# One map of SBUF for both stages of a fused attention and feed-forward kernel, without the barrier between them

## What was changed

All tiles of both stages get fixed places in one map of SBUF, by regions, and each buffer of the second stage waits only for the last use of its own region. The loads of quantized rows, w1 and the row scales are issued beside the last phases of the last group. The ladder of the last three tiles runs in the first 30 steps of the second stage. The row scales go to HBM tile by tile instead of through a transpose on TensorE. At the start, the 18 constants are split in three sets (4, 12 and 2), of which ScalarE issues 4 and SyncE the rest, and VectorE alone computes the low parts of `W_in`, without GpSimd. VectorE's and GpSimd's part of a unit comes one slot after ScalarE's, and the ladder's later pieces one slot later.

```diff
-LAST_SLOT = 24 * NAG + 28
+NSLOT = 24 * NAG
+LADDER_STEPS = 30
...
+    SIZES = {"small": 3616, "win": 32768, "wdx": 32768 + 16640, "wout": 32768,
+             "stream": RS * 4 * SW, "tern": 8192, "mid": 23936, "z": 16640, "ladder": 24576}
+    start, fill = {}, {}
+    off = (nc.sbuf_base + 31) // 32 * 32
+    for reg, size in SIZES.items():
+        start[reg] = fill[reg] = off
+        off += size
...
+    W_hi, W_lo = [], []
+    for reg, n in (("win", "Win"), ("wdx", "WD"), ("wout", "Wout")):
+        W_hi.append(at(reg, n + "_hi", [128, 8 * H], BF16))
+        W_lo.append(at(reg, n + "_lo", [128, 8 * H], BF16))
+    X_hi = [at("wdx", f"X_hi{i}", [128, 8 * AWM], BF16) for i in range(2)]
...
+    for reg in SIZES:
+        if reg != "small":
+            fill[reg] = start[reg]
+    w1q = at("win", "w1q", [128, 8 * DH], F8)
+    w2q = at("wout", "w2q", [128, 32 * H], F8)
+    hact = at("wdx", "hact", [128, RING * GW])
+    r1qg = [at("stream", f"r1qg{i}", [128, 8 * RQW], BF16) for i in range(2)]
+    hpre = [at("stream", f"hpre{i}", [128, 2 * HW]) for i in range(2)]
+    sc_a = [at("stream", f"sc_a{i}", [128, 2 * GW]) for i in range(2)]
+    habs = [at("tern", f"habs{i}", [128, 2 * GW]) for i in range(2)]
+    rmax2 = at("tern", "rmax2", [128, 2 * GW])
+    rmax = at("tern", "rmax", [128, GW])
+    hq_b = [at("mid", "hq_b0", [128, 32 * GW], BF16), at("z", "hq_b1", [128, 32 * GW], BF16)]
...
+    def wait_stream_done(eng):
+        for item in STREAM[-RS:]:
+            wait_used(eng, *item)
+    def wait_attention(eng, ph):
+        eng.wait_ge(attn_mm, 24 * (NAG - 1) + 8 * (ph + 1))
+    def wait_ladder(eng):
+        eng.wait_ge(lad_v, LV * NT)
+        eng.wait_ge(lad_a, LA * NT)
+        eng.wait_ge(lad_g, LG * NT)
+        eng.wait_ge(r1_st, 16 * NT)
+        eng.wait_ge(r1q_st, 16 * (NT + 1))
...
+    def sp_consts_mid(sp):
+        for dst, src in ((s_idf, id_f32), (s_hsel, hsel), (s_qmask, qmask), (bbc, b_B_cols),
+                         (bgate, b_gate), (s_boutc, b_out_cols), (hsA[0], hs_init),
+                         (hsA[1], hs_init), (s_convw, convw), (s_convb, convb)):
+            sp.dma_start(out=dst[:], in_=src[:]).then_inc(c_mid, 16)
+        sp.dma_start(out=xtm[0:81, :], in_=C_ext[:]).then_inc(c_mid, 16)
+        sp.dma_start(out=CA[0:1, 0:AWM], in_=hs_init[1:2, :]).then_inc(c_mid, 16)
...
+            if n == RS:
+                sp_consts_mid(sp)
+            if n == PLACE["w", 1, 0]:
+                sp_consts_late(sp)
...
-        sp.nop().then_inc(stage_done, 1)
-    def sp_group_loads(sp, g):
+    def sp_group_r1q(sp, g):
         a0 = g * GW
         if g >= 2:
             sp.wait_ge(m1_mm, NP * (g - 1))
+        sp.wait_ge(r1q_st, 16 * (2 * g + 4))
...
+    def sp_group_dq(sp, g):
+        a0 = g * GW
         if g >= 2:
             sp.wait_ge(h_ev, NP * (g - 1))
+        sp.wait_ge(dq_st, 16 * (2 * g + 3))
...
     def sp_stage_c(sp):
-        sp.wait_ge(dq_mv, 1)
-        sp.dma_start(out=dq_hbm[:], in_=dqrow[:]).then_inc(dq_st, 16)
+        wait_stream_done(sp)
+        sp_group_r1q(sp, 0)
+        for i in range(4):
+            sp.wait_ge(tb_st[i], 16 * 2 * NU // 4)
+        wait_attention(sp, 0)
         for qd in range(4):
             d = w1q[:].rearrange("p (c t) -> p c t", c=8)[:, :, qd * 1024:(qd + 1) * 1024]
             sp.dma_start(out=d, in_=w1q_hbm[:, qd * 1024:(qd + 1) * 1024].rearrange(
                 "(c p) t -> p c t", p=128)).then_inc(w1_ld[qd], 16)
-            if qd == 0:
-                sp_group_loads(sp, 0)
-        sp_group_loads(sp, 1)
+        sp_group_r1q(sp, 1)
+        wait_attention(sp, 1)
+        sp.wait_ge(y_lo, 8 * NAG)
+        sp_group_dq(sp, 0)
+        sp_group_dq(sp, 1)
+        wait_attention(sp, 2)
...
+            if g2 == 0:
+                wait_ladder(sp)
...
     def pe_stage_b(pe):
-        pe.wait_ge(const_ld, 16 * NCONST)
-        for slot in range(8):
-            pe_chunk(pe, slot)
-            pe_fold_b(pe, slot)
-        mm = pe.nop()
-        mm.then_inc(gt_mm, 1)
+        pe_chunk(pe, 0)
+        pe.wait_ge(c_early, 16 * NEARLY)
+        for c in range(8):
+            pe_fold_b(pe, c)
+            if c in (1, 3, 5):
+                pe_chunk(pe, (c + 1) // 2)
+        pe.nop().then_inc(gt_mm, 1)
+        pe_chunk(pe, 4)
+        pe.wait_ge(c_mid, 16 * NMID)
         pe_fold_rest(pe)
         pe_gates(pe, "xo", 0)
...
     def pe_stage_c(pe):
-        pe.wait_ge(stage_done, 1)
-        pe.transpose(ps_t[0:NT, 0:128], dqcols[:], s_idf[:]).then_inc(dq_tr, 1)
+        pe.wait_ge(z_ev, 8 * NAG)
+        pe.wait_ge(gate_sg, 2 * (NPRE + NAG))
+        pe.wait_ge(gate_u, NPRE + NAG)
+        pe.wait_ge(fin_v, 2)
         for i in range(NP * (NG + 2)):
             L, p = divmod(i, NP)
             q, g2 = L - 1, L - 2
+            if tile_piece(NSLOT + i, 0) is not None:
+                pe_transposes(pe, tile_piece(NSLOT + i, 0))
+            if i == 2 * NP:
+                pe.wait_ge(lad_v, LV * NT)
...
-        v.wait_ge(const_ld, 16 * NCONST)
+        v.memset(q_b[:], 0.0).then_inc(pad_v, 1)
+        for h in range(2):
+            dve_lo_stream(v, "xo", 0, h)
+        for c in range(8):
+            dve_lo_weight(v, 0, c)
+        v.wait_ge(c_mid, 16 * NMID)
         v.tensor_scalar(s_qm127[:], s_qmask[:], 127.0, None, OP.mult).then_inc(setup_v, 1)
         v.wait_ge(setup_v, 5)
-        dve_lo_stream(v, "xo", 0, 0)
-        for c in range(0, 8, 2):
-            dve_lo_weight(v, 0, c)
...
+    def dve_unit(v, slot):
+        u = tern_at(slot - 1)
...
+            dve_unit(v, slot)
             v.wait_ge(xp_hi, c + 1)
             v.tensor_sub(pB_l[:, s_], zS[g % 2][:, s_], pB_h[:, s_]).then_inc(xp_lo, 1)
...
     def dve_stage_c(v):
-        v.wait_ge(stage_done, 1)
-        v.memset(mhalf[:], -0.5).then_inc(cw_v, 1)
+        wait_stream_done(v)
+        wait_attention(v, 2)
+        v.wait_ge(t2_cast, 2 * NU)
+        for i in range(4):
+            v.wait_ge(tb_st[i], 16 * 2 * NU // 4)
         v.tensor_scalar(s_cw[:, 0:96], s_convw[:, 0:96], s_mean[:, 0:1], None, OP.mult
                         ).then_inc(cw_v, 1)
-        v.wait_ge(dq_tr, 1)
-        v.tensor_copy(dqrow[:], ps_t[0:NT, 0:128]).then_inc(dq_mv, 1)
-        v.wait_ge(cw_v, 2)
+        v.wait_ge(cw_v, 1)
...
+            if i < LADDER_STEPS:
+                dve_tile(v, NSLOT + i)
...
     def act_start(a):
-        for dst, src in ((bmt, B_cols), (s_binc, b_in_cols), (s_idf, id_f32), (bbc, b_B_cols),
-                         (wigt, ig_cols), (wfgt, fg_cols), (bgate, b_gate), (s_hsel, hsel),
-                         (s_qmask, qmask), (s_boutc, b_out_cols), (hsA[0], hs_init),
-                         (hsA[1], hs_init), (s_gamb, gamma_b), (s_betb, beta_b),
-                         (s_convw, convw), (s_convb, convb)):
-            a.dma_start(out=dst[:], in_=src[:]).then_inc(const_ld, 16)
-        a.dma_start(out=xtm[0:81, :], in_=C_ext[:]).then_inc(const_ld, 16)
-        a.dma_start(out=CA[0:1, 0:AWM], in_=hs_init[1:2, :]).then_inc(const_ld, 16)
+        for dst, src in ((s_binc, b_in_cols), (bmt, B_cols), (wigt, ig_cols), (wfgt, fg_cols)):
+            a.dma_start(out=dst[:], in_=src[:]).then_inc(c_early, 16)
...
+            a.wait_ge(lad_g, LG * t + 10)
+            if t >= 1:
+                a.wait_ge(dq_st, 16 * t)
+            a.dma_start(out=dq_hbm[t:t + 1, :].rearrange("a p -> p a"),
+                        in_=dqcols[:, t:t + 1]).then_inc(dq_st, 16)
...
+            if i < LADDER_STEPS:
+                act_tile(a, NSLOT + i)
+            if i == LADDER_STEPS:
+                wait_ladder(a)
...
     def pool_stage_b(gp):
-        gp.wait_ge(setup_v, 5)
-        pool_lo_stream(gp, "xo", 0, 1)
-        for c in range(1, 8, 2):
-            pool_lo_weight(gp, 0, c)
         for i in range(NPRE):
             pool_lo_stream(gp, "xq", i, 1)
-        for slot in range(8, LAST_SLOT):
-            g, r = divmod(slot, 24)
-            u = tern_at(slot)
+        gp.wait_ge(setup_v, 5)
+        gp.wait_ge(c_late, 16 * NLATE)
+        for slot in range(8, NSLOT + LADDER_STEPS):
+            pool_tile(gp, slot)
+            u = tern_at(slot - 1)
```

More of the change, by code:

```diff
@@ new lines, in build_nc, with at @@
+    start, fill = {}, {}
[3 more added lines that the diff above has]
+        off += size
+    def at(reg, name, shape, dt=F32):
+        size = 4 if dt == F32 else 1 if dt == F8 else 2
+        for n in shape[1:]:
+            size *= n
+        t = nc.alloc_sbuf_tensor_at(name, shape, dt, offset=fill[reg])
+        fill[reg] += (size + 31) // 32 * 32
+        assert fill[reg] <= start[reg] + SIZES[reg], (name, reg)
+        return t
@@ new lines, in build_nc @@
+    s_idf = at("small", "s_idf", [128, 128])
+    s_mean = at("small", "s_mean", [128, 2])
+    dqcols = at("small", "dqcols", [128, NT])
+    s_convw = at("small", "s_convw", [128, 3 * 32])
+    s_convb = at("small", "s_convb", [128, 32])
+    s_cw = at("small", "s_cw", [128, 3 * 32])
```

(190 more changed lines are left out.)

6 lines of the change are left out of this document (removed).

## The program it belongs to

```
x = _layernorm(x + attn(x))          # x: 4 x 4096 x 1024, f32
x = _layernorm(x + ffn(x))
attn: xp = x @ W_in + b_in
      ig, fg = sigmoid(xp @ W_ig + b_ig), sigmoid(xp @ W_fg + b_fg)
      Bx = (xp @ W_B + b_B) @ B_mat;  h = fg_t * h + ig_t * Bx_t over time (16 states)
      y = tanh(hs @ C_mat + xp @ W_D + b_D) @ W_out + b_out + xp, then layernorm * gamma + beta
ffn:  w1, w2 rounded to -1, 0, 1 by their mean magnitude; x and the hidden rounded to int8 by row
      h = silu(conv3(xq @ w1q.T));  out = hq @ w2q.T      # 1024 -> 4096 -> 1024
```

## Where the time went without the edit

| what | before |
|---|---|
| time, median of 3 runs | 1405.67 us |
| the three runs | 1369.1, 1405.67, 1445.97 us |
| the profiled execution's own time | 1366.29 us |
| its span on the slowest core | 1364.7 us |
| PE, DVE, ACT, POOL busy | 82%, 63%, 54%, 17% of the span |

### Profiler output for the unedited kernel

How to read it: one execution, slowest core, us unless ns; L and a number is a source line. 1 busy time by engine, 2 the same in 40 slices (tenths; PEclk the granted TensorE clock), 3 DMA queues, 4 the chain that set the end, 5 groups by cost and what they waited for, 6 DMA issues and landing times.

```text
span 1364.7 us, 25866 instructions; the slowest of 8 cores (1353.8 to 1364.7 us)
## 1 busy us (share of the span) xinstructions
PE 1119.1 (82%) x8427; PEld 841.9 (62%) x8427; DVE 854.8 (63%) x1548; ACT 737.0 (54%) x1171; POOL 236.8 (17%) x397
## 2 busy tenths in 40 slices
PE   0987799999987786899996036588898989898977
PEld 0446588888876675798885025455565656565633
DVE  2215636363655645656453529898988989898940
ACT  2216647575643553634131228686867768686841
POOL 2105001111233434532112200000000000000011
PEclk9989799999989887899998569899999989898989
DMA  6557777877686785751011165110122120201012
GB/s 200 163 176 238 213 215 232 247 235 244 192 227 186 204 235 156 244 194 58 25 55 41 45 165 156 48 29 1 63 43 59 32 65 26 72 18 48 17 62 78
DMA packets 88127, 170.80 MB, mean 125 GB/s; under 512 B 33581, under 2 KB 51681, under 8 KB 87994
## 3 DMA queue, kind: packets, MB, share of 16 engines
q1 hardware_dynamic: 78738, 146.06, 37.1%
q10 hardware_dynamic: 9256, 23.09, 4.8%
HBM read 133.17 MB, written 29.65 MB: 119 GB/s over the span
## 4 chain that ended last, share of the span: by engine, by line
PE 49%; DVE 15%; issue 14%; ACT 11%; DMA 5%; POOL 3%; ACTq 1%; SPq 1%; DVEq 1%; POOLq 0%
PE ps_a L563 11%; PE ps_a L564 10%; PE ps_a L565 10%; PE ps_o L610 6%; PE ps_m L629 5%; DVE hpre L939 3%; ACT sc_a L1220 2%; DMA o_t<-r_hbm 2%; ACT hq_b L1242 2%; DVE sc_a L920 2%; DVE hq_i L966 1%; DVE sc_a L928 1%; ACT hact L1231 1%; PE ps_tr L472 1%; PE ps_tr L494 1%
## 5 line engine op out<-in xcount | busy, mean ns | idle before, releaser
L629 PE MATMUL ps_m<-r1qg,w1q 128*128 128x258 bf16 x2048 | 260.7, 283 | 40.7 <-DVE hpre L939 26.3
L629 PEld LDWEIGHTS ps_m<-r1qg,w1q 128*128 128x128 fp8e4 x2048 | 205.0, 101 | 99.2 <-issue 48.2
L610 PE MATMUL ps_o<-w2q,hq_b 128*128 128x512 fp8e4 x1024 | 241.6, 384 | 1.6 <-ACT hq_b L1242 1.6
L1220 ACT ACTIVATE sc_a<-hpre,s_convb,s_cw 128x256 f32<-128x256 f32 x256 | 138.8, 589 | 97.2 <-DVE hpre L939 96.8
L563 PE MATMUL ps_a<-pB_h,WD_hi 128*128 128x256 bf16 (+1 forms) x512 | 143.6, 280 | 38.0 <-DVE pB_l L887 26.6
L563 PE MATMUL ps_a<-X_hi,Win_hi 128*128 128x256 bf16 (+1 forms) x512 | 140.2, 274 | 34.1 <-DVE Win_lo L676 29.1
L610 PEld LDWEIGHTS ps_o<-w2q,hq_b 128*128 128x128 bf16 x1024 | 101.6, 99 | 105.6 <-issue 7.8
L563 PE MATMUL ps_a<-X_hi,Wout_hi 128*128 128x256 bf16 (+1 forms) x512 | 142.8, 279 | 18.6 <-DVE X_lo L894 17.1
L564 PE MATMUL ps_a<-pB_l,WD_hi 128*128 128x256 bf16 (+1 forms) x512 | 144.1, 281 | 0.0
L565 PE MATMUL ps_a<-pB_h,WD_lo 128*128 128x256 bf16 (+1 forms) x512 | 143.6, 281 | 0.0
L564 PE MATMUL ps_a<-X_lo,Wout_hi 128*128 128x256 bf16 (+1 forms) x512 | 143.0, 279 | 0.0
(11 more groups left out here) (143 smaller groups left out, 1936.6 us busy)
## 6 DMA issues: line engine op xcount, KB each, us to landing
stream<-w1t_f SPq DMA_DIRECT2D x64, 512.0 KB, 6.0
stream<-w2t_f SPq DMA_DIRECT2D x64, 512.0 KB, 5.3
stream<-xo_fm SPq DMA_DIRECT2D x16, 520.0 KB, 4.7
stream<-xq_fm SPq DMA_DIRECT2D x16, 520.0 KB, 5.0
xtm<-x_tm ACTq DMA_DIRECT2D x16, 512.0 KB
r_hbm<-ab ACTq DMA_DIRECT2D x16, 512.0 KB
o_t<-r_hbm SPq DMA_DIRECT2D x16, 512.0 KB, 4.3
out_tm<-o_t SPq DMA_DIRECT2D x16, 512.0 KB, 2.8
```

The source lines that it names most:

```text
L610: mm = pe.matmul(ps_o[:, nh * 512:(nh + 1) * 512], hq_b[g % 2][:, c * GW + si * 128:c * GW + si * 128 + 128], w2q[:, c * H + nh * 512:c * ...
L629: mm = pe.matmul(ps_m1[n % 2][:, i * 512:i * 512 + HW], w1q[:, c * DH + m * 128:c * DH + m * 128 + 128], r1qg[L % 2][:, c * RQW + 1:c * RQ ...
L1220: a.activation(sc_a[n % 2][:, i * GW:(i + 1) * GW], hpre[n % 2][:, i * HW + 1:i * HW + 1 + GW], AF.Identity, bias=s_convb[:, m:m + 1], sca ...
```

## Timing with the edit

| | before | after |
|---|---|---|
| median of 4 runs | 1387.38 us | 1411.04 us |
| lowest and highest | 1365.38 to 1445.97 us | 1402.61 to 1456.13 us |
| profiled execution, span of its slowest core | 1366.29, 1364.7 us | 1402.61, 1401.1 us |
| ratio, 95% interval | | 1.03 [1.02, 1.04] |

The change makes the kernel 3% slower. The ratio leaves out executions in which one die ran at a lower granted clock, which is why it is not that of the medians.

What follows compares the result with a forecast made beforehand. The prediction took the seam, 69 us with TensorE almost idle, as the large place to gain. From 1366 us it took 35 (seam), 8 (start) and 12 (later slot), giving 1311; it predicted 1310 us, range 1270 to 1348.

Steps and rivals of the forecast that it cites:

- the last tiles' work: Normalizing three tiles, moved into second-stage steps where VectorE is already busy: 30 us of VectorE work charged, plus a few for waits.
- the start: Kernel start, TensorE waiting 27.9 us for low parts of W_in behind constants no longer waited for: 8 us gained.
- The seam: Last attention eviction to first feed-forward matmul: nearly all of 69 us leaves the path, about 35 us gained net.
- The adverse case: Ladder waits grow 30 second-stage steps by 3 us instead of 1, seam gives nothing, start 10 us later: about 1376 us.
- The later slot: VectorE's part of a unit one slot later waits less for ScalarE: 12 us of TensorE's 26.6 us pB_l wait gained.

## Review

### Why the prediction was wrong

It forecast 1310 us (1270 to 1348) and a faster kernel with a chance of 0.91; measured are 1402.6 us for the profiled execution, against 1366.3 before, and a kernel 3% slower.

**The main cause is a store that the sum left out.** The change stores the row scales tile by tile, 128 values of 4 bytes from 128 partitions side by side in HBM, 17 times, where the kernel before turned them on TensorE and stored them once. The prediction costed the loads, the last tiles' work and the start, and gave this store no term and no reason for leaving it out. It costs 143.2 us: with stores of one 512-byte row of ones in its place, and all else as in the changed kernel, the span falls from 1401.1 to 1257.9 us. Added to the kernel before, the same stores take it from 1366 to 1455 us though nobody reads them; spread over rows 512 bytes apart they add 0.23%. So it is the many small writes into one short stretch of HBM that cost, not the waits of the issuing engine, which the kernels with row stores and with spread stores have as well, and not the packets' number.

**Why so small a store reaches the end of the kernel.** Behind one of them the DMA engines are 94% busy for 19 us and move 79 GB/s, where 315 GB/s follow; behind each of the first ten it is 57 to 144 GB/s, with row stores 153 to 293. Attention lives on a stream of weight blocks through five buffers, and blocks that are turned into fp8 must be stored before their buffers come free; both were held up. GpSimd waited 127.0 us for stores of such blocks (35.9 before), VectorE 75.2 us for GpSimd (0.8 before), and its evictions, which TensorE needs, stood behind that. Of the 143.2 us, 139.4 lie in attention (its last eviction at 808.3 against 668.9 us). With the stores attention ends at nearly the same time whether the rest of the change is there (808.3 us) or not (807.0); without them it ends at 668.9 and 735.9. The stores thus hid the whole of what the rest gains in attention, which is why they cost more here than in the kernel before.

The Trainium skill, "DMA: Bandwidth & Descriptors", section "Specifications", says that transfers under 512 bytes are not at line rate, since they are read, modified and written. The runs show a price only for such writes that share a short stretch, since the same 4-byte writes 512 bytes apart cost 0.23%; that bytes are read first is not shown here. The Trainium skill says in the same page's section "Rules for kernel authors" that a strided last dimension becomes one descriptor per element. The count of packets is near that: with the 17 stores added to the kernel before, one queue has 2448 more (11704 against 9256), 144 to a store of 128 values.

**The seam was right.** The seam is the time from the last eviction of attention to the first of the feed-forward stage. The forecast was that the first feed-forward matmul follows the last eviction of attention within a few microseconds, and that normalizing and quantizing the last three tiles costs some 30 us in the second stage, net 35 us. Measured in the changed kernel: the seam went from 73.0 to 5.4 us, the second stage grew from 555.8 to 587.4, net 36.0 us; without the column stores net 39.8. The adverse case, that this work stalls each of 30 steps by 3 us, did not come. It was also added up too low: 30 steps of 3 us are 90 us, 21 more than the 69 us of the seam, so that with its 10 us at the start it led to about 1397 us and not 1376.

**The start was right in kind, half in size.** Counted were 8 us for constants that no longer hold up the first matmuls. The first matmul of the W_D phase starts at 140.5 us before and at 125.8 after: 14.7 us, for all changes of the start together (124.2 and 127.8 us in two kernels with row stores and the same start).

**The later slot was mis-sized by four.** The change moves VectorE's and GpSimd's part of turning a weight block into fp8 one slot behind ScalarE's. The prediction took 12 us for it, of the 26.6 that TensorE waited for pB_l, the low part that VectorE writes. Undoing the later slot alone, in the kernel with row stores, costs 50 us (1310.72 against 1260.24), and TensorE's waits for pB_l go from 2.4 to 24.0 us, those for X_lo, another low part, from 4.6 to 13.6. The term was read from one wait of TensorE; VectorE's own row for these blocks was to be read too, which in the kernel before says

```profile
DVE tk L853 <- ACT stream L1181: 47.3, 28, 4.6
```

that is 47.3 us for ScalarE's scaled block in the same slot, and what TensorE waits for stands behind that. From 362 to 615 us TensorE started 1760 matmuls, busy for 210.9 us at a granted clock of 0.89, with the parts in one slot, and 2222, busy for 246.6 us at 0.99, with the later slot; how much of the 50 us came from the clock was not separated.

**The sum without the missed term.** With row stores attention is 67.0 us shorter than before (16.3 to the start of the W_D phase, 50.7 behind it), the seam 68.8 shorter, the second stage 29.0 longer: 106.8 us, which gives the span of 1257.9 us. The forecast gain of 55 us was half of this, and the stores took 143.2 back.

**Open.** Stores were tried at 4 and at 512 bytes of distance; between them nothing was, and what in the DMA engines or in HBM makes them wait was not looked into. The row stores were of ones; the changed kernel with its row scales turned first, or spread out, was not run, so the 1260 us lack the price of that. TensorE also shows 37.7 us of waits in attention for which the trace has no releaser (longest 9.8), and none in the kernel with row stores; whether its instructions came late through the same engines is not shown.

### What to carry to other kernels

List every transfer that a change adds by packet size and by address, and not by bytes alone: a store of one f32 from each partition into adjacent HBM is 512 bytes, and behind it the 16 DMA engines moved 79 GB/s for some 19 us. Where values lie one to a partition, store them as a row, or space them apart (512 bytes was tried). Where two engines work on one block in turn inside a pipelined loop, try the second engine's part one step behind the first's, since evictions that TensorE waits for can stand behind that engine's wait for the block; here this was worth 50 us.
